# Attention scores of two heads: one exponential instruction per tile instead of two, and a regular order of the score slots

### What is the reference?

```python
def _L0_conv_ref(x, gn_w, gn_b, qkv_w, qkv_b, proj_w, proj_b):
    xn = group_norm(x, gn_w, gn_b)
    qkv = jnp.einsum('oc,bchw->bohw', qkv_w, xn) + qkv_b[None, :, None, None]
    q, k, v = jnp.split(qkv, 3, axis=1)          # each reshaped to (b, 4, 64, 1024)
    attn = jnp.einsum('bhdm,bhdn->bhmn', q, k) / math.sqrt(head_dim)
    attn = jax.nn.softmax(attn, axis=-1)
    out = jnp.einsum('bhmn,bhdn->bhdm', attn, v).reshape(b, c, h, w)
    out = jnp.einsum('oc,bchw->bohw', proj_w, out) + proj_b[None, :, None, None]
    return x + out
```

### Which lines change?

Three things change. The two exponential instructions of a tile, one per head and bank, become one over both banks, which waits for both heads' scores and raises the semaphore by two. The two strings of `LANES` become regular: head 0 has its fill ahead of the parts of a tile and head 1 behind them, so that head 1's parts stand one slot ahead of head 0's; the number of slots (34), parts and fills is as before. And since the part that adds the row maxima now comes first for head 1, both heads wait for the rows to be loaded.

```diff
-LANES = ("SSSSSFSSSFSSSSSFSSFSSSFSSSFSSSSFSF", "FSFSSSFSSSSSFSSFSSSSSFSSFSSSSSFSSS")
+LANES = ("FSSSS" * 2 + "FSSS" * 6, "SSSSF" * 2 + "SSSF" * 6)
...
+        def s_banks(g, kt):
+
+            return S[:, 2 * ((g + kt) % 2):2 * ((g + kt) % 2) + 2, :]
...
-                    if kt == 0 and a == 0:
+                    if kt == 0:
                         pe.wait_ge(rows_loaded, 32 * (BLOCKS * i + b + 1))
...
-                for a in range(2):
-                    act.wait_ge(s_done, 2 * (STEPS * i + s) + a + 1)
-                    nc.scalar.activation(prob[:, s % PBUF, a, :], s_bank(BLOCKS * i + s // KT, s % KT, a), ACT.Exp, scale=D ** -0.5).then_inc(exp_done, 1)
+                act.wait_ge(s_done, 2 * (STEPS * i + s) + 2)
+                nc.scalar.activation(prob[:, s % PBUF, :, :], s_banks(BLOCKS * i + s // KT, s % KT), ACT.Exp, scale=D ** -0.5).then_inc(exp_done, 2)
```

### Where does the old version spend its time?

How to read it: one execution, slowest core, us unless ns; L and a number is a source line. 1 busy time by engine, 2 the same in 40 slices (tenths; PEclk the granted TensorE clock), 3 DMA queues, 4 the chain that set the end, 5 groups by cost and what they waited for, 6 DMA issues and landing times.

```text
span 234.6 us, 3754 instructions; the slowest of 8 cores (230.8 to 234.6 us)
## 1 busy us (share of the span) xinstructions
PE 220.3 (94%) x1292; PEld 130.5 (56%) x1292; DVE 180.8 (77%) x330; ACT 118.0 (50%) x223; POOL 115.1 (49%) x83
## 2 busy tenths in 40 slices
PE   7899999999996999999999996999999989999880
PEld 7786788637535637778356432565573544373230
DVE  2497998998975952699479980799799995668974
ACT  2186447908716944887076402492392676000734
POOL 5027213899996766999605103288076304500300
PEclk9999999999997999999999997999999999999998
DMA  6690000002001000000212220041121100100044
GB/s 123 185 215 32 0 1 5 0 0 65 0 3 45 3 1 0 1 3 10 57 46 47 77 68 27 0 128 19 43 63 50 45 0 1 48 0 0 1 179 179
DMA packets 8402, 10.38 MB, mean 44 GB/s; under 512 B 2688, under 2 KB 4416, under 8 KB 8384
## 3 DMA queue, kind: packets, MB, share of 16 engines
q1 hardware_dynamic: 8384, 10.15, 15.9%
HBM read 7.96 MB, written 2.13 MB: 43 GB/s over the span
## 4 chain that ended last, share of the span: by engine, by line
PE 65%; POOL 10%; DVE 7%; DMA 6%; issue 5%; ACT 4%; SPq 1%; ACTq 0%; POOLq 0%; DVEq 0%
PE S L965 15%; PE R L758 10%; POOL psum_p L426 7%; PE S L944 6%; PE S L946 4%; PE R L923 4%; DVE mx L1175 4%; PE S L948 4%; PE S L758 4%; PE R L840 3%; DMA xin<-in_x_dram 3%; DMA z_dram<-zc 2%; PE S L893 2%; PE R L893 2%; PE R L833 1%
## 5 line engine op out<-in xcount | busy, mean ns | idle before, releaser
L1175 DVE TENSOR_REDUCE mx<-R 128x1 f32<-128x512 f32 x120 | 73.2, 681 | 7.6 <-PE R L923 7.5
L1035 ACT ACTIVATE prob<-S 128x512 f32<-128x512 f32 x128 | 65.2, 604 | 6.4 <-PE S L952 5.8
L965 PE MATMUL S<-prob,V 128*64 128x512 f32 x256 | 56.9, 595 | 0.0
L946 PE MATMUL S<-q_hi,k_lo 64*128 64x512 f32 x128 | 48.2, 406 | 0.0
L426 POOL TENSOR_TENSOR psum_p<-psum_p,prob 128x1024 f32<-128x1024 f32 x18 | 45.0, 2501 | 1.2
L923 PE MATMUL R<-k_hi,q_hi 64*128 64x512 f32 x120 | 42.1, 412 | 0.0
L944 PE MATMUL S<-q_hi,kd_hi 64*128 64x512 f32 x96 | 39.2, 433 | 0.0
L965 PEld LDWEIGHTS S<-prob,V 128*64 128x64 f32 x256 | 18.2, 137 | 33.9 <-issue 32.9
L948 PE MATMUL S<-q_lo,kd_hi 64*128 64x512 f32 x96 | 35.9, 397 | 0.0
L426 POOL TENSOR_TENSOR psum_p<-prob 128x1024 f32<-128x1024 f32 x8 | 19.2, 2404 | 21.4 <-ACT prob L1035 21.4
L657 POOL TENSOR_TENSOR o<-o,rz 128x512 f32<-128x512 f32 x7 | 10.5, 1497 | 34.0 <-DMA rz<-z_dram 34.0
(11 more groups left out here) (201 smaller groups left out, 370.4 us busy)
## 6 DMA issues: line engine op xcount, KB each, us to landing
ex_early<-in_experts_dram SPq DMA_DIRECT2D x6, 352.0 KB, 3.6
rz<-z_dram SPq DMA_DIRECT2D x14, 128.0 KB, 3.1
out_dram<-prob SPq DMA_DIRECT2D x6, 256.0 KB, 2.2
xin<-in_x_dram SPq DMA_DIRECT2D x4, 256.0 KB, 5.1
x<-in_x_dram SPq DMA_DIRECT2D x4, 256.0 KB, 6.6
V<-in_experts_dram SPq DMA_DIRECT2D x2, 352.0 KB, 3.4
prob<-in_wqkv_dram SPq DMA_DIRECT2D x4, 128.0 KB, 4.5
zc<-zrow SPq DMA_DIRECT2D x28, 1.0 KB, 1.7
```

Source lines behind the costliest of these rows:

```text
L946: last = nc.tensor.matmul(s_bank(g, kt, a), k_lo[own(a), p, keys], q_hi[own(a), p, px(hf)], start=False, stop=False, skip_group_check=True)
L965: last = nc.tensor.matmul(pv_bank(BLOCKS * i + b)[own(a), :], V[:, i, b // NH, kt, a * D:a * D + D], prob[:, s % PBUF, a, :], start=(kt == ...
L1035: nc.scalar.activation(prob[:, s % PBUF, a, :], s_bank(BLOCKS * i + s // KT, s % KT, a), ACT.Exp, scale=D ** -0.5).then_inc(exp_done, 1)
L1175: nc.vector.reduce_max(mx[:, g % 2, nh, QT * a + q:QT * a + q + 1], place(("fill", 0, number)), AX.X).then_inc(max_read, 1)
```

### What were the times without the change?

| | before |
|---|---|
| median of 3 runs | 235.22 us (234.75 to 236.99) |
| the profiled execution, its own time | 236.58 us |
| its span on the slowest core | 234.6 us |
| spans of the 8 cores | 230.8 to 234.6 us |
| TensorE matmul busy | 220.3 us, 94% |
| VectorE busy | 180.8 us, 77% |
| ScalarE busy | 118.0 us, 50% |
| GpSimd busy | 115.1 us, 49% |
| share of TensorE in the chain that ended last | 65% |

### What was predicted before the run?

The prediction took TensorE's chain to be bound by the turnaround of bank pairs in eight score stretches: about 5.9 us lost, some 0.8 hidden, so 235.2 + 5.1 = 240.3 us, range 236.3 to 244.3.

### Did it help?

New time over old: 1.0119, so slower.

The changed kernel takes 237.57 us in the median of 20 runs, against 234.64 us for the kernel before, also in 20 runs: a ratio of 1.0119 (95% interval 1.0096 to 1.0143), so 1.2% slower. Disturbed runs are left out of the ratio; they are why the single runs reach up to 266 us.

What follows compares the result with a forecast made beforehand.

Steps and rivals of the forecast that it cites:

- The pace of ScalarE: Exponentials in a score stretch: one of 1024 columns takes 1.04 us, 0.92 back to back, gaining ScalarE 0.06 us a tile.
- The turnaround of a pair of banks: Score stretch: refilling and emptying a pair of banks takes 2.30 us for two tiles, where ScalarE now sets 1.96.
- a restart of TensorE: Score stretch: the wait for banks also adds about 0.1 us when TensorE starts again.
- The stretches: Eight score stretches on TensorE's chain: each grows by 0.7 us, about 5.9 us in all.
- a little at the start: Start of a score stretch: an unsized deduction from the loss, leaving 0.7 us for each stretch.
- What is hidden: Where the next job waits for the row maxima anyway: some 0.8 us of the loss does not show.
- The other side: Score stretches: scores stay ahead, ScalarE's 0.06 us a tile over about 48 tiles comes off, 232.5 us; faster by over 1%: 0.14.

### Why the prediction had the cause right and the size wrong

**The main cause.** The change costs time because each pair of score banks is turned round more slowly. The wide exponential starts only when both heads' scores of a tile are done, and gives both banks back only at its end, while TensorE needs the first bank again at once. With only two pairs of banks the two engines wait for each other at every tile: tiles come 1.11 us apart instead of 0.98. The late start is what the runs show to be enough. With the new slot order kept, but two narrow exponentials, each started at its own head's end, the leading head first, the kernel took 235.53 us (before 234.7, changed 237.6); letting neither start before both heads are done, and changing nothing else, brought 237.78 us. What the late release of the first bank adds was not separated from it. The cost is about 6 us in the score stretches; 2.9 us of it reached the time of the kernel (234.64 to 237.57), because other waits of TensorE further on shrank by about 3 us.

**The pace of ScalarE: right.** The forecast took 1.04 us for the wide exponential, alone, and 0.92 back to back, from the slope between the 256- and 512-column ones; measured were 1.026 and 0.90 us, against 0.98 for two narrow ones. But a shorter time on ScalarE was worth nothing, since it then stood waiting for scores. The Trainium skill's page "ScalarE: Activation LUTs", section "What ACT_TABLE_LOAD costs", gives 186 ns + 0.833 ns a column for an instruction with immediate scale and bias, and an overlap of about 93 ns between neighbours. That would be 1.039 us by an estimate from the page; the trace agrees within 2% on the length, and shows 0.12 us of overlap.

**The turnaround of a pair of banks: right in kind, too long in size.** The forecast added up the leading head's first slot to the other head's last, the hand-over, the wide exponential and the hand-back to 2.30 us for two tiles, plus 0.1 for a restart of TensorE; measured were 2.19 to 2.23 us (2.19 from 123.89 to 126.08). That is close as a total, but what costs time is only the excess over the 1.96 us of before: forecast 0.34, or 0.44 with the restart, measured 0.23 to 0.27. The restart itself is there (a first matmul after a wait lasts 0.49 to 0.50 us, others 0.39). What was left out is that head 0's fill runs before the wait, so both heads start at once when it ends and the slot between them is gone during a wait.

**The stretches: right as a number, in part by luck.** Forecast was 0.7 us for each of eight, 5.9 us in all (eight times 0.7 is 5.6). The 0.7 does not follow from the terms: 0.44 us for each of the three rounds or so of a stretch is 1.3, and "a little at the start" would have to take off nearly half. The excess was too large and the deduction, for which no reason was given, made up for it. On a core with full clock the seven undisturbed ones grew by 0.45 to 0.87 us, 5.2 us in all, and the third by 0.85 us once its wait for another engine is taken out of both: 6.0 us. The tiles account for it: six of eight come 0.13 us later each.

**What is hidden: this step failed.** The forecast let only 0.8 us be swallowed, at places where TensorE waits for the row maxima anyway. It had looked at one stretch and carried its loss to the end of the kernel. The traces show three other waits of TensorE on that way, for ScalarE's copy of an output, for GpSimd's normalisation and for VectorE's mixing of weights: on one core 1.83, 1.80 and 0.76 us before, 0.63, 0.58 and none after. There they gave back 3.2 us of the 6.0 (3.0 in the mean of the eight cores; the core as a whole lost 3.4 us, 0.6 of it outside the stretches and not traced). Of the first wait's 1.20 us, 0.47 came from the new slot order, which puts two more slots ahead of it. With ScalarE's copy placed earlier in both kernels, so that the first wait makes room for a shorter one (0.93 us without the change, 1.16 with it), the same change costs 1.96% (4.6 us) instead of 1.19% (2.8 us), close to the 5.1 us that was forecast. That run does not price the first wait by itself: in that pair the second wait did not shrink either (0.81 us without the change, 1.31 with it), and the clock was kept on both sides. Its interval, about 3.3 to 5.9 us, does not reach down to 2.8, but just touches that of the 2.8 (2.3 to 3.4). The second and third wait were not taken away by a run of their own; that they gave back their part is read from the traces.

**The clock: not foreseen, and small.** Before, the granted clock fell to about half (0.51 over 2 us, so the lower level of 1.2 GHz) behind the first long wait on five of the eight profiled cores, and behind the second on one; in the changed kernel it fell behind neither. Of 96 records of the kernel before, each one core in one execution, 29 had a mean clock under 0.99, and of 136 of the changed one, 7. The median core lost 3.4 us (230.8 to 234.2) and the slowest core, which is the metric, 2.7 us (232.7 to 235.4). That the kept clock accounts for this difference of 0.7 us fits the records, and was not isolated.

**The other side: refuted.** The forecast's way to a gain was that the scores stay ahead and the turnaround does not bind. From the third tile of a stretch on, every tile shows the wait instead. (Its 232.5 us is also 0.2 too high by its own terms: 48 times 0.06 us off 235.2 is 232.3.) What the slots' new order does for the merge is the larger lesson: with one wide exponential in the old order the kernel took 280 us, as the matmuls that would finish one tile stood in the queue behind a wait of the tile after it. The new order with two narrow exponentials, each started as soon as its head is done, costs 0.9 us, and there pairs of fills wait 5.6 us in all for VectorE; in the changed kernel that wait is 0.4 us, so the 0.9 is no share of its loss.

### What carries over to other kernels?

Before two instructions that empty double-buffered banks are made one, add up the whole round of a bank pair: filling it by the later producer, the hand-over, the wide instruction and the hand-back; if that exceeds what the two buffers' work takes, the saved fixed cost buys nothing (here 0.08 us a tile was saved on ScalarE, and each tile came 0.13 us later). With an in-order queue, put every part of a tile ahead of the first instruction that waits for the next free bank; this was worth 42 us here (280.0 against 237.6, of which a few us are a lower clock). And when a loss repeats in many stretches, follow it along the chain to the end: each wait for another engine on the way gives back up to its own length.

### What did the runs show of the hardware?

- Two exponentials of 512 columns back to back cost 0.49 us each though each lasts 0.604; the wide one of 1024 lasts 1.026 and costs 0.90. Merging two instructions saved 0.08 us a pair on this engine.
- A wait of TensorE of 1.82 to 1.88 us was followed on five of eight cores by a granted clock of down to 0.50 to 0.52 (over 2 us) before it came back within 6 us, and on the others by no fall (core 2 stayed at 1.00 through the same wait). Third stretches with the fall took 12.03 to 12.09 us, those without 10.55 to 10.57. So a shorter wait can pay twice on the slowest core.
- Matmuls of the two heads, on different rows of the array, run beside each other: a pair of them starts every 0.23 us in the free run, and after a common wait the first parts of both heads, which stand one slot apart in the program, started at the same time (two in 0.50 us, where one takes 0.49).
